# Gated delta attention on one core: the two value heads' small inverse products on separate halves of the partitions

**Trace summary.** How to read it: one execution, slowest core, us unless ns; L and a number is a source line. 1 busy time by engine, 2 the same in 40 slices (tenths; PEclk the granted TensorE clock), 3 DMA queues, 4 the chain that set the end, 5 groups by cost and what they waited for, 6 DMA issues and landing times. The chain is left out here.

```text
span 5173.4 us, 92884 instructions
## 1 busy us (share of the span) xinstructions
PE 4783.1 (92%) x33236; PEld 4034.2 (78%) x33236; DVE 3891.6 (75%) x7782; ACT 3016.7 (58%) x9830; POOL 690.7 (13%) x740
## 2 busy tenths in 40 slices
PE   5999875999999999999969989399999999999998
PEld 3577754888888888888845877378888888888887
DVE  6837797888878878878852488877787877777876
ACT  1134544777777777777721454266666666666665
POOL 0000000221121121122100000011212111212121
PEclk7999987999999999999979999699999999999999
DMA  1022322222222222222200232222222222222222
GB/s 54 27 83 101 124 99 84 77 78 69 77 81 74 77 78 69 81 77 76 67 29 25 94 119 103 99 77 79 74 75 82 69 77 78 71 77 83 69 77 61
DMA packets 481684, 397.20 MB, mean 77 GB/s; under 512 B 302280, under 2 KB 377592, under 8 KB 480782
## 3 DMA queue, kind: packets, MB, share of 16 engines
q1 hardware_dynamic: 481230, 391.29, 25.0%
HBM read 287.79 MB, written 103.38 MB: 76 GB/s over the span
## 5 line engine op out<-in xcount | busy, mean ns | idle before, releaser
L1116 DVE SCALAR_TENSOR_TENSOR conv_l<-mix_l,taps_l,conv_l 128x512 f32<-128x512 f32 x1152 | 865.0, 751 | 271.1 <-ACT conv_l L948 243.9
L757 PE MATMUL pj_l<-x_high,w_high_l 128*128 128x512 f32 x1280 | 586.7, 458 | 159.5 <-ACT w_high_l L957 159.5
L757 PE MATMUL pj_l<-x_high,w_low_l 128*128 128x512 f32 x1280 | 512.0, 400 | 0.1
L757 PE MATMUL pj_l<-x_low,w_high_l 128*128 128x512 f32 x1280 | 512.1, 400 | 0.0
L1318 POOL TENSOR_TENSOR fac_l<-den_l,powers 128x4 f32<-128x4 f32 x256 | 257.7, 1007 | 1833.5 <-DVE den_l L1239 1830.6
L922 PE MATMUL gb_l<-wo_l,gT_l 128*128 128x256 f32 x2048 | 481.7, 384 | 0.0
L404 PE MATMUL pk_l<-x_high,wf_high_l 128*128 128x512 f32 x1024 | 425.0, 415 | 20.9 <-DVE wf_low_l L490 20.9
L1084 ACT ACTIVATE Z_l<-gb_l 128x128 f32<-128x128 f32 x1024 | 266.7, 290 | 296.9 <-PE gb_l L913 296.9
L922 PEld LDWEIGHTS gb_l<-wo_l,gT_l 128*128 128x128 f32 x2048 | 370.0, 190 | 73.9 <-ACT Z_l L1084 31.0
L1249 DVE SCALAR_TENSOR_TENSOR x<-gb_l,fac_l,x 128x256 f32<-128x256 f32 x1024 | 413.1, 476 | 10.1
L757 PEld LDWEIGHTS pj_l<-x_high,w_high_l 128*128 128x128 f32 x1280 | 241.3, 189 | 229.1 <-ACT w_high_l L957 159.8
(11 more groups left out here) (188 smaller groups left out, 10884.5 us busy)
## 6 DMA issues: line engine op xcount, KB each, us to landing
rows_l<-rows_dram SPq DMA_DIRECT2D x128, 1024.0 KB, 5.5
k_dram<-kT_l SPq DMA_DIRECT2D x128, 256.0 KB, 2.0
kk_dram<-key_kkS_l SPq DMA_DIRECT2D x128, 256.0 KB, 2.0
kq_l<-k_dram SPq DMA_DIRECT2D x128, 256.0 KB, 3.3
kkS_l<-kk_dram SPq DMA_DIRECT2D x128, 256.0 KB, 5.7
w_raw_l<-in_wx SPq DMA_DIRECT2D x32, 640.0 KB
t_dram<-lane_t_l SPq DMA_DIRECT2D x6, 1536.0 KB, 6.9
key_taps_l<-in_ktaps SPq DMA_DIRECT2D x32, 256.0 KB, 3.7
```

The costliest lines, as they stand in the source:

```text
L757: ins = nc.tensor.matmul(pj_bank(c, t), wt[:, k, t, :], xt[:, k, :, at], start=(k == 0 and n == 0), stop=(k == KD - 1 and n == 2))
L1116: ins = nc.vector.scalar_tensor_tensor(out, mix[:, t, :, i:i + P], wt(i), out, ALU.mult, ALU.add)
```

**Timings so far.**

| what | value |
|---|---|
| time, median of three runs | 5176.11 us |
| the profiled execution's own time | 5175.35 us |
| its span in the profile | 5173.4 us |
| PE busy | 4783.1 us, 92% |
| DVE busy | 3891.6 us, 75% |
| ACT busy | 3016.7 us, 58% |
| stretch of 3400 to 4800 us, in the second layer's attention | 50 steps, 28.0 us each |
| the phases L845 and L857 in that stretch | 57.1 us each, as L829 |

**Computes.**

```python
def step(S, inp):
    qt, kt, vt, gt, bt = inp
    S = S * jnp.exp(gt)[..., None, None]
    pred = jnp.einsum('bhk,bhkv->bhv', kt, S)
    u = (vt - pred) * bt[..., None]
    S = S + jnp.einsum('bhk,bhv->bhkv', kt, u)
    o = jnp.einsum('bhk,bhkv->bhv', qt, S)
    return (S, o)
_, oT = jax.lax.scan(step, S0, (qT, kT, vT, gT, bT))
...
xn = _layernorm(x, axis=-1)
x = x + _L0_attn_ref(xn, ...) + _L0_ffn_ref(xn, ...)
xn = _layernorm(x, axis=-1)
x = x + _L1_attn_ref(xn, ...) + _L1_ffn_ref(xn, ...)
```

**Change tried.** The operands of the two heads' small products lie on different halves of the partitions: W, Xd and the masked corner (now a tensor of its own, corner_a) hold head 0 on partitions 0 to 63 and head 1 on 64 to 127. The phases L816 and L829 write head 0 to the lower and head 1 to the upper half of the output partitions. In every phase the loop goes over b outside and g inside, so that matmuls of the two heads alternate. One ScalarE copy of 128x256 takes the place of two of 64x256 for the first Z. The two VectorE copies of 32x256 into W become four of 32x128. ScalarE's copy of the large corner, one of 64x512, becomes two of 64x256. The DMAs of Xd and W are eight in a step where they were four, with the same bytes. Semaphores of the two heads are joined for the phases L816 and L829.

The core of the diff:

```diff
@@ -593,8 +593,9 @@
         run = sb("run_columns", [P, TILES, VHEADS])
         X = sb("X", [P, GROUPS, WIDE])
         Te = sb("Te", [P, GROUPS, BATCH, HALF])
-        W = sb("W", [HALF, GROUPS, BATCH, P])
-        Xd = sb("Xd", [HALF, GROUPS, BATCH, HALF])
+        W = sb("W", [P, BATCH, P])
+        Xd = sb("Xd", [P, BATCH, HALF])
+        corner_a = sb("corner_a", [P, 2, BATCH, HALF])
         Z = sb("Z", [P, GROUPS, WIDE])
         y = sb("y", [P, GROUPS, WIDE])
         S = sb("S", [P, 2, GROUPS, WIDE])
@@ -696,10 +700,15 @@
                 def load_blocks(h, c):
                     sp.dma_start(Te[quad(0), :, :, quad(0)], blocks_of(h, c, 0)).then_inc(te_in, 16)
                     sp.dma_start(Te[quad(2), :, :, quad(1)], blocks_of(h, c, 2)).then_inc(te_in, 16)
-                    sp.dma_start(Xd[quad(0), :, :, quad(1)], transposed_blocks_of(h, c, 1)).then_inc(xd_in, 16)
-                    sp.dma_start(Xd[quad(1), :, :, quad(0)], transposed_blocks_of(h, c, 3)).then_inc(xd_in, 16)
-                    sp.dma_start(W[quad(0), :, :, quad(0)], blocks_of(h, c, 0)).then_inc(w_blocks_in, 16)
-                    sp.dma_start(W[quad(1), :, :, quad(1)], blocks_of(h, c, 1)).then_inc(w_blocks_in, 16)
+                    for g in range(GROUPS):
+                        low, high = quad(2 * g), quad(2 * g + 1)
+                        t1, t3 = (transposed_blocks_of(h, c, q)[:, g, :, :] for q in (1, 3))
+                        sp.dma_start(Xd[low, :, quad(1)], t1).then_inc(xd_in, 16)
+                        sp.dma_start(Xd[high, :, quad(0)], t3).then_inc(xd_in, 16)
+                    for g in range(GROUPS):
+                        low, high = quad(2 * g), quad(2 * g + 1)
+                        sp.dma_start(W[low, :, quad(0)], blocks_of(h, c, 0)[:, g, :, :]).then_inc(w_blocks_in, 16)
+                        sp.dma_start(W[high, :, quad(1)], blocks_of(h, c, 1)[:, g, :, :]).then_inc(w_blocks_in, 16)
 
                 def load_diagonal(h, c):
                     by_b = X[:, :, :].rearrange("p g (b n) -> p g b n", b=BATCH)
@@ -807,61 +816,64 @@
                             project(nh, ncn, t, 1, False)
 
                     fill(0)
-                    for g in range(GROUPS):
-                        if not first:
-                            pe.wait_ge(res_ok[g], BATCH * it - BATCH // 2)
-                        pe.wait_ge(ap_ok, 6 * it + g + 1)
-                        pe.wait_ge(te_in, 32 * (it + 1))
-                        for b in range(BATCH):
-                            ins = nc.tensor.matmul(gb[0:HALF, 1, g, part(b)], ap[:, c % 2, g, b, 0, 0:HALF],
+                    if not first:
+                        pe.wait_ge(res_ok[0], BATCH * it - BATCH // 2)
+                    pe.wait_ge(ap_ok, 6 * it + 2)
+                    pe.wait_ge(te_in, 32 * (it + 1))
+                    for b in range(BATCH):
+                        for g in range(GROUPS):
+                            ins = nc.tensor.matmul(gb[half(g), 1, 0, part(b)], ap[:, c % 2, g, b, 0, 0:HALF],
                                                    Te[:, g, b, :], start=True, stop=True)
-                        ins.then_inc(z32_mm[g], 1)
+                    ins.then_inc(z32_mm, 1)
                     fill(1)
-                    pe.wait_ge(xd_in, 32 * (it + 1))
-                    for g in range(GROUPS):
-                        pe.wait_ge(z_cp[g], 2 * it + 1)
+                    pe.wait_ge(xd_in, 64 * (it + 1))
+                    pe.wait_ge(z32_cp, it + 1)
                     if not last:
                         keys_token_major(nh, ncn, False)
-                    for g in range(GROUPS):
-                        if not first:
+                    if not first:
+                        for g in range(GROUPS):
                             pe.wait_ge(res_ok[g], BATCH * it)
-                        for b in range(BATCH):
-                            ins = nc.tensor.matmul(gb[0:HALF, 0, g, part(b)], Xd[:, g, b, :], Z[0:HALF, g, part(b)],
-                                                   start=True, stop=True)
-                        ins.then_inc(dx_mm[g], 1)
+                    for b in range(BATCH):
+                        for g in range(GROUPS):
+                            ins = nc.tensor.matmul(gb[half(g), 0, g, part(b)], Xd[half(g), b, :],
+                                                   Z[half(g), 0, part(b)], start=True, stop=True)
+                    ins.then_inc(dx_mm, 1)
                     if not last:
                         project(nh, ncn, 2, 0, False)
                         project(nh, ncn, 2, 1, False, (0, 1))
-                    pe.wait_ge(w_blocks_in, 32 * (it + 1))
-                    pe.wait_ge(w_up, 2 * (it + 1))
+                    pe.wait_ge(w_blocks_in, 64 * (it + 1))
+                    pe.wait_ge(w_up, 4 * (it + 1))
                     if not last:
                         project(nh, ncn, 2, 1, False, (2,))
-                    for g in range(GROUPS):
-                        for b in range(BATCH):
-                            ins = nc.tensor.transpose(gb[:, 1, g, part(b)], W[:, g, b, :], eye[0:HALF, 0:HALF])
-                        ins.then_inc(turn_mm[g], 1)
-                    for g in range(GROUPS):
-                        for b in range(BATCH):
-                            ins = nc.tensor.matmul(gb[HALF:, 0, g, part(b)], ap[0:HALF, c % 2, g, b, 0, HALF:],
-                                                   W[:, g, b, 0:HALF], start=True, stop=True)
-                        ins.then_inc(z64_mm[g], 1)
+                    for b in range(BATCH):
+                        for g in range(GROUPS):
+                            ins = nc.tensor.transpose(gb[:, 1, g, part(b)], W[half(g), b, :], eye[half(g), half(g)])
+                            if b == BATCH - 1:
+                                ins.then_inc(turn_mm[g], 1)
+                    for b in range(BATCH):
+                        for g in range(GROUPS):
+                            ins = nc.tensor.matmul(gb[HALF:, 0, g, part(b)], corner_a[half(g), c % 2, b, :],
+                                                   W[half(g), b, 0:HALF], start=True, stop=True)
+                            if b == BATCH - 1:
+                                ins.then_inc(z64_mm[g], 1)
                     fill(3)
                     pe.wait_ge(x_in, 32 * (it + 1))
-                    pe.wait_ge(x_cp, 3 * it + 1)
-                    for g in range(GROUPS):
-                        pe.wait_ge(z_cp[g], 2 * it + 2)
+                    pe.wait_ge(x_cp, 4 * it + 1)
+                    for g in range(GROUPS):
+                        pe.wait_ge(z_cp[g], it + 1)
                     if not last:
                         queries_token_major(nh, ncn, False)
-                    for g in range(GROUPS):
-                        for b in range(BATCH):
-                            ins = nc.tensor.matmul(gb[0:HALF, 0, g, part(b)], Z[HALF:, g, part(b)],
+                    for b in range(BATCH):
+                        for g in range(GROUPS):
+                            ins = nc.tensor.matmul(gb[half(g), 0, g, part(b)], Z[HALF:, g, part(b)],
                                                    X[HALF:, g, b * P + HALF:(b + 1) * P], start=True, stop=True)
-                        ins.then_inc(x64_mm[g], 1)
+                            if b == BATCH - 1:
+                                ins.then_inc(x64_mm[g], 1)
                     fill(4)
 
                     if c > 0:
                         for g in range(GROUPS):
-                            pe.wait_ge(x_cp, 3 * (it + 1))
+                            pe.wait_ge(x_cp, 4 * (it + 1))
                             pe.wait_ge(s_ok[g], 3 * h + c)
                             for b in range(BATCH):
                                 ins = nc.tensor.matmul(gb[:, 0, g, bank(b)], kq[:, c % 2, b, 0, :],
@@ -1010,9 +1022,14 @@
                         ins = nc.scalar.activation(ke[:, g, bank(b)], ktok[:, bank(b)], ACT.Copy, scale=last)
                     ins.then_inc(ke_ok, 1)
 
-                def copy_z(g, it, rows, kind, done):
-                    act.wait_ge(done[g], it + 1)
-                    nc.scalar.activation(Z[rows, g, 0:BATCH * HALF], gb[rows, kind, g, 0:BATCH * HALF],
+                def copy_z32(it):
+                    act.wait_ge(z32_mm, it + 1)
+                    nc.scalar.activation(Z[:, 0, 0:BATCH * HALF], gb[:, 1, 0, 0:BATCH * HALF],
+                                         ACT.Copy).then_inc(z32_cp, 1)
+
+                def copy_z(g, it):
+                    act.wait_ge(z64_mm[g], it + 1)
+                    nc.scalar.activation(Z[HALF:, g, 0:BATCH * HALF], gb[HALF:, 0, g, 0:BATCH * HALF],
                                          ACT.Copy).then_inc(z_cp[g], 1)
 
                 corner = lambda t, rows, cols: t[rows, :, :].rearrange("p g (b n) -> p g b n", b=BATCH)[:, :, :, cols]
@@ -1033,8 +1050,9 @@
                 def copy_corner(it):
                     for g in range(GROUPS):
```

(36 more changed lines are left out.)

**Estimate beforehand.** TensorE was taken to bound the kernel; of 1.75 us a step saved by overlap, much would be caught by copies and ScalarE's chain, leaving 0.55 us: 128 x 0.55 = 70 us, giving 5106 us, range 5010 to 5215.

**After the run.** New time over old: 0.9833, so faster.

The changed kernel took 5089.88 us, the median of four runs (5084.54 to 5095.04), against 5175.96 us for the kernel before in the same comparison: a ratio of 0.9833, 95% interval 0.9816 to 0.985. The profiled execution's span is 5082.5 us where it was 5173.4, so 90.9 us less, 0.71 us for each of the 128 steps.

The account below looks back on a forecast made before the run.

Parts of the forecast that it names:

- TensorE bounds the kernel where the change acts: Stretch 3400 to 4800 us: TensorE is the limit, busy 1392.2 of 1400 us at full clock, 28.0 us a step.
- neighbours on different parts of the array overlap: Five phases of small products: neighbours on different rows or columns overlap; wholly overlapping pairs would save 2.65 us a step.
- a third of the phases' 5.3 us a step would go: Five phases of small products: 1.75 us a step saved, as weight loads and starts still pass one after the other.
- four copies into W take 1.2 us: VectorE's W copies: four of 128 elements take 1.2 us, where two of 256 take 0.86 us.
- The wait put at 0.3 us a step: TensorE's need of W: the longer W copies bring back about 0.3 us a step of waiting.
- ScalarE's unbroken work: ScalarE works without pause to the end of the large corner's copy; TensorE can pull ahead at most 0.5 to 0.8 us.
- the joined Z copy saves 0.25 us: ScalarE's earlier Z copy: two copies (0.63 us) fall to one, some 0.25 us less.
- the split corner costs 0.15: ScalarE's copy of the large corner: made as two copies, it costs about 0.15 us more.
- 0.55 us a step stays: Whole step: the gain left after copies and waits is 0.55 us, 70 us over 128 steps.
- The way to the slower side: Alternating tiles don't overlap; W copies and split corner copy cost 0.4 us a step: 5227 us; slower given 0.27.
- VectorE's work up to the gate: Third chunk of a head: VectorE too works almost without pause up to the gate; no separate size given.

**Why the prediction was right, and where it was off.**

The main cause: with the two heads' operands on different halves of the partitions and issued alternately, TensorE loads and starts the small products of the two heads side by side and runs them in 409.8 us instead of 679.7, 269.9 us less. Only 90.9 us of that reached the end, 0.71 us a step. Three of the five phases stand in a stretch that ScalarE bounds: it works 5.2 us on end from the copy of the key transposes to the copy of the second Z, before and after the change alike. They save 1.18 us a step, and TensorE's way through that stretch got 0.20 us shorter. The first phase stands ahead of it, and its 0.46 us came back whole. With 0.5 us a step of ScalarE's squares of the keys left out, which stand in that stretch, the kernel took 45 to 59 us less still; with half of VectorE's copies into W left out it took 4 to 14 us less, as 69 of the 94 us of waiting moved on to ScalarE's copy of the second Z.

- That TensorE bounds the kernel where the change acts: right. It was busy 1392.2 of 1400 us in the stretch from 3400 to 4800 us, and 1342.6 after. But ScalarE was close behind. In the mean step the query transposes started 0.61 us after its second Z copy, and now, when TensorE waits for that copy, 0.37 us after it: 0.24 us was all that TensorE could pull ahead there.
- That neighbours on different parts of the array overlap: right, and shown from both sides. Alternating the heads with everything in the same place left the products at 680.0 us and the time at a ratio of 0.9994. Separate halves with the heads one after the other gave 556.2 us and 5146.78 us.
- That a third of the phases' 5.3 us a step would go, 1.75 us: too small. 2.11 us went (269.9 us over 128 steps), 40%. The reason given, that weight loads and starts still pass one after the other, was wrong: in the trace the loads start in pairs 6 or 7 ns apart, where before each came 55 to 58 ns after the last, and the time with any load under way fell from 128.6 to 69.7 us in one of the phases. A phase did not halve (1.14 us became 0.68, not 0.57) because its last record lasts as long as before.
- That four copies into W take 1.2 us: 1.24 us was measured. The wait put at 0.3 us a step was underestimated: weight loading stands idle some 0.7 us there (94.2 us in 130 waits), partly since TensorE arrives earlier. This hardly matters for the time, because the next wait would have taken most of it.
- That ScalarE's unbroken work, from the key transposes to the corner's copy, lets TensorE pull ahead by no more than 0.5 to 0.8 us a step: right that ScalarE is the limit, and the size came out at 0.71 us, but that was partly luck. No sum led to 0.5 to 0.8. The step it was read from is a third chunk, where three more weight copies (1.02 us) stand ahead of the corner's copy; there, and else only in the last step of a layer, TensorE now waits about 1.0 us for that copy, and a third chunk gained only 0.30 us in the first layer and 0.08 in the second. In the other chunks the wait behind ScalarE's work is that for the second Z copy, and they gained 0.60 to 1.07 us. Most of the 0.71 us is the first phase's saving, which this limit does not touch.
- That the joined Z copy saves 0.25 us and the split corner costs 0.15: 0.24 (0.63 to 0.39 us) and 0.19 to 0.20 us (0.59 to 0.78 or 0.79). What the joined copy is worth in time no run took apart; up to the key transposes, behind which ScalarE's stretch begins, the step gained 0.45 us, no more than the first phase's own 0.46.
- That 0.55 us a step stays, giving 5106 us: measured 5089.88 us. The term that was mis-sized is this last one, 0.55 against 0.71 us; two errors stand behind it, a larger overlap (2.11 us, not 1.75) and a larger loss to waits and copies (1.4 us a step, not 1.2), and they partly cancel.
- The way to the slower side, alternating tiles that don't overlap at all: it did not occur. That the split copies would have made the kernel slower by themselves was not tried; no run had the new placement without any overlap.

That VectorE's work up to the gate holds TensorE in the third chunk of a head: a little. The transposes behind the gate waited 35.4 us where it was 17.2, nearly all of it in the second layer, which alone has the gate ahead of them. By chunk of that layer the trace has 10.7, 7.1 and 17.1 us, before 0, 3.3 and 13.4, so that the third chunk's waiting grew by 3.7 us alone. No run took this apart.

**What to carry to other kernels.**

Where products use half of the array, put independent ones on different rows or columns and alternate them; the same order in the same place brings nothing. Before counting the gain, follow the other engines from the same fork to the next point where TensorE must wait for them: an engine with no idle time in between keeps that much of the time, whatever TensorE saves. When a wait is taken away, look at the next one in program order, and see whether the time moved or only the wait.

**What the runs showed of the hardware.**

Separate columns did as well as separate rows. The first phase uses all 128 rows and splits the columns, the last has both heads on the same 64 rows and splits the columns, the Z64 phase splits the rows and shares the columns: 88.6, 87.6 and 87.2 us, 1.67 to 1.69 times as fast as before. The Trainium skill, page TensorE: Matmul & The Clock Gate, section Part 3: Packing small matmuls — row/col tiling, says that a weight load overlaps matmuls in flight only when the row group differs. The last phase, 147.7 to 87.6 us with the same rows, speaks against "only", and the measurement decides. The Trainium skill, page TensorEngine Tiling (Array Packing), section Theoretical Speedup, puts a side of 64 or less at up to 2x; this case got 1.69x at best, and for the transposes 1.54x (91.3 to 59.2 us).

Nor had I expected that one changeover is worth so much: with four products of one head and then four of the other, a phase took 0.96 us instead of 1.14, and four transposes followed by four took nearly the same time as eight alternated (60.6 against 59.2 us in the whole kernel). So TensorE does not wait for the end of the first head's work to start the second's. In such a phase of products (16 records, medians over 128 phases) the weight loads start one by one, 55 to 58 ns apart, up to the fifth; then come three pairs 2 to 4 ns apart, then single ones again. The loads of the transposes, four records a head, come in pairs 13 to 15 ns apart from the first on.
